# Slice attention's score product in three fp32r products per chunk, from high and low parts

## The diff under test

The transposed rows leave their bank twice: ScalarE writes a rounded copy `xt_h` (fp32r), and VectorE writes the rest, bank minus `xt_h`, as `xt_l`. The weights are split in the same way once, before the main pass. Each chunk's float32 product becomes three fp32r products, high x high, high x low, low x high, into the same bank. VectorE's list of stages gains `lower_turned` at lag 2, ahead of `divide`; TensorE waits for `turned_low` where it waited for `turned_copied`.

```diff
@@ -1197,6 +1197,7 @@
     ctx, sb, sem = phase(k)
     PD = 2 * SD
     W = D + H1
+    FR = mybir.dt.float32r
     with ctx:
         w_fx, w_sl = sb("w_fx", [P, KC, SI]), sb("w_sl", [P, KC, SI])
         w_x_t = sb("w_x_t", [SD, SH, D])
@@ -1210,7 +1211,9 @@
         gat_bias, den = sb("gat_bias", [P, D]), sb("den", [P, NT * H1])
         lifted = sb("lifted", [P, 2, U, D])
         mv = sb("mv", [P, 5, NT])
-        xn, xt = sb("xn", [P, 4, D + 1]), sb("xt", [P, 4, D])
+        xn = sb("xn", [P, 4, D + 1])
+        xt_h, xt_l = sb("xt_h", [P, 4, D], FR), sb("xt_l", [P, 4, D], FR)
+        sl_h, sl_l = sb("sl_h", [P, KC, SI], FR), sb("sl_l", [P, KC, SI], FR)
         soft = sb("soft", [P, 4, SI])
         peak, total = sb("peak", [P, 4, SH]), sb("total", [P, 4, SH])
         soft_t = k.large[:, 0:PAIRS * NP].rearrange("p (i a n) -> p i a n", a=PAIRS, n=P)
@@ -1221,7 +1224,7 @@
         high, mass = sb("high", [PD, PAIRS]), sb("mass", [PD, PAIRS])
         sender = Sender(k, sem)
         S = {n: sem(n) for n in (
-            "bias_loaded", "loaded", "zeroed", "dve_step", "divided", "biased", "rectified", "attended", "counted",
+            "sl_high", "sl_low", "turned_low", "bias_loaded", "loaded", "zeroed", "dve_step", "divided", "biased", "rectified", "attended", "counted",
             "stats_ready", "sqrt_ready", "scaled", "fused", "copied", "bias_out", "bias_in", "w_ready", "normed", "turned",
             "turned_copied", "product", "raised", "lowered", "weighed", "tokens", "soft_turned", "soft_kept", "fixed",
             "mid_pe", "mid_dve", "mid_act", "cut", "result", "added", "peaked", "summed", "whole")}
@@ -1322,6 +1325,8 @@
                         temp[:].unsqueeze(2).to_broadcast([P, SH, SD]), ALU.mult)
                 last.then_inc(S["w_ready"], 1)
                 count_tiles(GROUPS - 1)
+                dve.wait_ge(S["sl_high"], 1)
+                nc.vector.tensor_tensor(sl_l[:], w_sl[:], sl_h[:].bitcast(F32), ALU.subtract).then_inc(S["sl_low"], 1)
                 dve.wait_ge(S["counted"], GROUPS)
                 emit_moments(k, dve, k.stats, mv, S["stats_ready"], S["sqrt_ready"], step)
                 nc.vector.scalar_tensor_tensor(out=mv[:, 2, :], in0=mv[:, 0, :], scalar=-1.0, in1=mv[:, 4, :],
@@ -1357,7 +1362,12 @@
                         in1=total[:, o, :].unsqueeze(2).to_broadcast([P, SH, SD]),
                         op0=ALU.mult, op1=ALU.mult).then_inc(S["cut"], 1)
 
-                staggered(dve, [(divide, 4), (raise_scores, 3)])
+                def lower_turned(i, o):
+                    dve.wait_ge(S["turned_copied"], i + 1)
+                    nc.vector.tensor_tensor(xt_l[:, o, :], k.ps[:, 0, bass.ts(o % 2, D)], xt_h[:, o, :].bitcast(F32),
+                                            ALU.subtract).then_inc(S["turned_low"], 1)
+
+                staggered(dve, [(lower_turned, 2), (divide, 4), (raise_scores, 3)])
 
                 step = Steps(dve, S["mid_dve"])
                 dve.wait_ge(S["tokens"], NT)
@@ -1418,6 +1428,8 @@
 
             @block.scalar
             def _(act):
+                act.wait_ge(S["w_ready"], 1)
+                nc.scalar.copy(sl_h[:], w_sl[:]).then_inc(S["sl_high"], 1)
                 emit_sqrt(k, act, mv, S["stats_ready"], S["sqrt_ready"])
                 act.wait_ge(S["fixed"], 3)
                 act.wait_ge(S["scaled"], 1)
@@ -1434,7 +1446,7 @@
 
                     if not isinstance(i, int) or i >= 4:
                         act.wait_ge(S["product"], i - 3)
-                    nc.scalar.copy(xt[:, o, :], k.ps[:, 0, bass.ts(o % 2, D)]).then_inc(S["turned_copied"], 1)
+                    nc.scalar.copy(xt_h[:, o, :], k.ps[:, 0, bass.ts(o % 2, D)]).then_inc(S["turned_copied"], 1)
 
                 def exponents(i, o):
                     act.wait_ge(S["lowered"], i + 1)
@@ -1469,27 +1481,29 @@
                         nc.tensor.matmul(k.ps[:, c, bass.ts(h, SD)], w_x_t[:, h, bass.ts(c, P)], w_slice[:],
                                          start=True, stop=True)
                 nc.tensor.matmul(k.ps[0:SH, 2, 0:SD], b_x[:], w_slice[:], start=True, stop=True).then_inc(S["fused"], 1)
-                pe.wait_ge(S["w_ready"], 1)
+                pe.wait_ge(S["sl_low"], 1)
                 pe.wait_ge(S["copied"], 1)
 
                 def turn(i, o):
                     pe.wait_ge(S["normed"], i + 1)
 
                     if not isinstance(i, int) or i >= 2:
-                        pe.wait_ge(S["turned_copied"], i - 1)
+                        pe.wait_ge(S["turned_low"], i - 1)
                     for c in range(KC):
                         last = nc.tensor.transpose(k.ps[:, 0, o % 2 * D + c * P:o % 2 * D + (c + 1) * P],
                                                    xn[:, o, bass.ts(c, P)], k.ident[:])
                     last.then_inc(S["turned"], 1)
 
                 def project(i, o):
-                    pe.wait_ge(S["turned_copied"], i + 1)
+                    pe.wait_ge(S["turned_low"], i + 1)
 
                     if not isinstance(i, int) or i >= 2:
                         pe.wait_ge(S["raised"], i - 1)
                     for c in range(KC):
-                        last = nc.tensor.matmul(k.ps[:, 2 + o % 2, :], xt[:, o, bass.ts(c, P)], w_sl[:, c, :],
-                                                start=c == 0, stop=c == KC - 1)
+                        x_h, x_l = xt_h[:, o, bass.ts(c, P)], xt_l[:, o, bass.ts(c, P)]
+                        for n, (x, w) in enumerate(((x_h, sl_h), (x_h, sl_l), (x_l, sl_h))):
+                            last = nc.tensor.matmul(k.ps[:, 2 + o % 2, :], x, w[:, c, :], start=c == 0 and n == 0,
+                                                    stop=c == KC - 1 and n == 2)
                     last.then_inc(S["product"], 1)
 
                 def sum_tokens(i, o):
```

## What the kernel has to compute

```python
# x = layernorm(rows), heads H = 8, D = 64, G = 64
fx_mid = (x @ W_fx + b_fx)   # split in heads
x_mid  = (x @ W_x + b_x)     # split in heads
slice_weights = softmax((x_mid @ W_slice + b_slice) / temp, axis=-1)
slice_norm  = slice_weights.sum(axis=2)
slice_token = einsum('bhnc,bhng->bhgc', fx_mid, slice_weights) / (slice_norm[..., None] + 1e-05)
# small attention among the 64 slices of a head, then
out_x = einsum('bhgc,bhng->bhnc', out_slice, slice_weights)
out   = out_x @ W_out + b_out
```

## Baseline

| what, from the trace of before | us |
|---|---|
| span; PE busy; DVE busy; ACT busy; POOL busy | 2311.4; 1798.5; 1633.9; 656.0; 1417.8 |
| main pass, 960 to 1072: PE busy, DVE busy, ACT busy (of 112) | 105.77, 86.41, 51.88 |
| granted TensorE clock in that stretch (1 is full) | 0.98 |
| score product (L1491) there: 100 passes, mean of one | 0.617 |
| softmax on DVE, 128x512: add bias, maximum, subtract, sum, divide | 0.683, 0.686, 0.691, 0.686, 0.754 |
| a subtraction-like DVE operation 128x256 with one operand in a bank (L2029) | 0.42 |
| POOL's last edge record of this stage starts; DVE still adds results | 1135.84; 1140.40 |

### One profiled run, no edit

One profiled execution on the slowest core, in us unless ns is written; L12 is line 12 of the kernel. 1 busy time (PEld: TensorE's weight loads), 2 busy tenths in 40 slices (PEclk: granted clock), 3 DMA queues, 4 the chain that ended last, 5 costly groups with the idle time before them and its releaser, 6 DMA issues. The chain is left out here.

```text
span 2311.4 us, 42995 instructions
## 1 busy us (share of the span) xinstructions
PE 1798.5 (78%) x10548; PEld 1399.2 (61%) x10549; DVE 1633.9 (71%) x3702; ACT 656.0 (28%) x1314; POOL 1417.8 (61%) x1430
## 2 busy tenths in 40 slices
PE   4978815888898894498886988888887898449993
PEld 2557714666666663366744866666665666439993
DVE  6969984888888885875555877777774666486774
ACT  4410001222122220242012433333333443317761
POOL 1977775777777776777545777777773110017771
PEclk8979956888888886698888999999998989569996
DMA  3122204444444444000023444444433000422225
GB/s 116 37 66 81 64 24 106 113 112 113 112 112 112 113 112 82 6 1 1 1 87 84 104 106 105 105 105 106 105 105 48 0 0 0 135 105 81 86 87 192
DMA packets 218851, 186.76 MB, mean 81 GB/s; under 512 B 153103, under 2 KB 183059, under 8 KB 218520
## 3 DMA queue, kind: packets, MB, share of 16 engines
q0 software_dynamic: 58624, 126.32, 20.0%
q1 hardware_dynamic: 157010, 56.36, 9.9%
q10 hardware_dynamic: 3142, 3.20, 0.4%
HBM read 160.03 MB, written 25.70 MB: 80 GB/s over the span
## 5 line engine op out<-in xcount | busy, mean ns | idle before, releaser
L173 POOL DMA_INDIRECT tab_rec_src<-edge_rec,pos_i x392 | 406.4, 1037 | 164.9 <-issue 123.4
L1737 POOL DMA_INDIRECT p_rows<-tab_msg_rows,p_rec x416 | 397.2, 955 | 159.2 <-issue 159.2
L981 POOL DMA_INDIRECT p_rows<-tab_gat_rows,p_rec x416 | 393.3, 946 | 126.7 <-issue 126.4
L1162 PE MATMUL banks<-p_msg,p_hot 128*128 128x264 f32 x832 | 301.6, 504 | 6.5 <-DVE large L1048 6.3
L1909 PE MATMUL banks<-large,p_hot_t 128*128 x832 | 208.9, 395 | 79.1 <-DVE p_msg L1792 78.2
L1162 PEld LDWEIGHTS banks<-p_msg,p_hot 128*128 128x128 f32 x832 | 176.6, 242 | 93.5 <-DVE large L1048 62.8
L1909 PEld LDWEIGHTS banks<-large,p_hot_t 128*128 128x128 f32 x832 | 152.7, 192 | 132.5 <-issue 114.8
L1792 DVE TENSOR_TENSOR p_msg<-banks,p_rows 128x512 f32<-128x512 f32 x208 | 141.8, 688 | 121.8 <-DMA p_rows<-tab_msg_rows,p_rec 110.2
L1919 PE MATMUL banks<-p_msg,p_hot 128*128 128x257 f32 x832 | 199.7, 382 | 3.3 <-ACT p_msg L1860 3.3
L1048 DVE TENSOR_TENSOR large<-large,banks 128x264 f32 x416 | 177.4, 426 | 30.1 <-PE banks L1162 2.4
L1037 DVE TENSOR_TENSOR p_msg<-p_rows,banks 128x512 f32<-128x512 f32 x208 | 142.1, 683 | 74.6 <-DMA p_rows<-tab_gat_rows,p_rec 74.4
(11 more groups left out here) (519 smaller groups left out, 3884.0 us busy)
## 6 DMA issues: line engine op xcount, KB each, us to landing
p_low<-tab_low_rows SPq DMA_DIRECT2D x14, 896.0 KB
p_rec<-tab_rec_gat SPq DMA_DIRECT2D x416, 9.0 KB
p_rows<-tab_gat_rows,p_rec POOLq DMA_INDIRECT x416, 2.8
p_rec<-tab_rec_src SPq DMA_DIRECT2D x416, 1.0 KB
p_rows<-tab_msg_rows,p_rec POOLq DMA_INDIRECT x416, 2.8
tab_rec_src<-edge_rec,pos_i POOLq DMA_INDIRECT x392
p_w_l<-in_e_w SPq DMA_DIRECT2D x8, 512.0 KB, 7.4
p_w<-in_e_w SPq DMA_DIRECT2D x8, 512.0 KB
```

The lines of the kernel that those rows point to most:

```text
L173: nc.gpsimd.indirect_dma_start(table[0:EP, :], bass.IndirectOffsetOnAxis(ap=k.pos_i[:, c:c + 1], axis=0), k.edge_rec[:, 2 * c:2 * c + 2], ...
L981: nc.gpsimd.indirect_dma_start(rows[:, s, :], None, t["gat_rows"][:, :], bass.IndirectOffsetOnAxis(ap=rec[:, s, 0:1], axis=0)).then_inc(ro ...
L1162: nc.tensor.matmul(k.ps[:, PRODUCTS + n, 0:W], hot[:, c * BATCH + n, :], msg[:, c, n, :], start=True, stop=True).then_inc(multiplied, 1)
L1737: nc.gpsimd.indirect_dma_start(rows[:, s, :], None, t["msg_rows"][:, :], bass.IndirectOffsetOnAxis(ap=rec[:, s, 0:1], axis=0)).then_inc(ro ...
```

## A guess before measuring

VectorE, with ScalarE's exponential, was taken to bound the main pass. About 50 us for the ring and 1 us for the low weights, with TensorE partly at low clock in all 70 us more, gave 2382 us, range 2352 to 2425.

## On the chip

The kernel now needs 2.4% more time.

The changed kernel takes 2368.08 us (median; 2363.7 to 2369.47) against 2310.76 us for the kernel before (four runs of each): a ratio of 1.0245, 95% interval 1.0221 to 1.0269, or 57 us slower. The span of the profiled execution is 2365.8 us (2311.4 before).

What follows compares the result with a forecast made beforehand.

Steps and rivals of the forecast that it cites:

- the ring: Main pass: divide end to copy end, subtraction, next divide form a closed chain; 6.7 us a tile, about 50 us in all.
- the lower clock: Main pass: TensorE idles some 2.7 us per tile and its granted clock falls; step about 7.6 us in the mixed case.
- VectorE bounds the main pass, and TensorE's saving earns nothing.: Main pass: VectorE, with ScalarE's exponential, sets 4.55 us a tile; fp32r saves 0.33 us on TensorE, which does not bound it.
- The added subtraction is not the cost, its wait is.: Main pass, VectorE: the 0.42 us subtraction alone fits the 0.69 us gap, but it waits for ScalarE's copy.
- The case that was named as the strongest on the other side: Main pass: copy early enough, subtraction fits the 0.69 us gap, step stays 4.55 us, kernel 2312 us; within 0.5% given 0.05.
- The end of the stage moves with the main pass.: Small attention behind the main pass: implied, not stated, that it keeps its length; no size given.
- About 1 us for the low weights.: Before the main pass: preparing the low weights, on VectorE's path, adds about 1 us.

## Looking back

### Why the prediction was right, and which of its terms were off

**The main cause** is the place of the new subtraction in VectorE's queue. It stands ahead of the divide of two tiles earlier, and waits for ScalarE's copy of a transpose that TensorE issues last in its step, behind token sums that wait for the previous divide. With only this place changed, so that the subtraction comes last in VectorE's step, the kernel takes 2313.4 us instead of 2368.1: 54.7 of the 57.3 us are gone, while every added operation is still done. With TensorE kept busy by filler transposes, so that its clock stayed full, a step still took 6.5 to 6.7 us for 4.55 before: the ring is the larger part, the lower clock the smaller.

- *VectorE bounds the main pass, and TensorE's saving earns nothing.* Right. With the subtraction last, the six fp32r passes (0.23 us apart) are in place of the float32 product, which was forecast to save 0.33 us of TensorE's time, and the step is 4.56 us, as before; the kernel is 1.0015 times as long as before (1.0003 to 1.0027). Before, VectorE waited 0.69 us per tile, for the exponential alone.
- *The added subtraction is not the cost, its wait is.* Right. One takes 0.42 us. Between divide and scores, where it waits for nothing, it adds 0.34 us a step and the kernel takes 2325.5 us. Placed first it stood idle for 73.1 us in 25 tiles. The Trainium skill, "TensorE: Matmul & The Clock Gate", section "Architectural detail: the array is 16× 32×32, not 1× 128×128", has it that VectorE's queue is strictly first in, first out; the trace agrees: in a round of the changed kernel the exponential was done at 1092.73 (start 1092.10, 0.63 us), and the sums of the divide behind the subtraction began only after it, at 1094.91. The case that was named as the strongest on the other side, a subtraction that fits into the 0.69 us and leaves the kernel at 2312 us, is what the order with the subtraction last gives (2313.4 us), and not what the change gave.
- *The ring (divide, transposes and sums on TensorE, ScalarE's copy, subtraction, next divide) is 6.7 us a tile.* Right to about 0.1 us: 6.5 to 6.7 us where the clock is full, 6.64 on average. With the float32 product back and the subtraction still first, the full-clock step is 6.87 us and the kernel takes 2386.0 us, so the ring does not hang on fp32r. Against the 4.57 us of the kernel with the subtraction last, 22 steps cost 22 x (6.64 - 4.57) = 45 us; forecast were 50, for 23 steps against 4.55.
- *The clock falls with TensorE's idle time.* That it falls was right, how often was not. TensorE idled for 2.54 to 2.81 us a round, where 2.7 were forecast. The forecast had a part of each tile's work at the low clock, steps of 7.6 us, 20 us in all; measured were 16 rounds wholly at full clock and six, in part at the low clock, of 8.0 to 9.6 us, 7.16 us on average. Each of these six begins, after the idle time, with weight transposes of 1.1 us instead of 0.66. With filler transposes that cut the idle time per step from 2.64 to 0.89 us, the granted clock rose from 0.91 to 1.00 and the 22 steps shrank by 11.6 us together, the size of this term. The same page of the Trainium skill, section "A second HAM failure mode: psum-queue depth-cycling", tells of a matmul kernel in which frequent short idles between groups of matmuls make the clock swing between its two levels; the trace agrees, with single passes of 0.39 and of 0.63 us in neighbouring steps.
- *The end of the stage moves with the main pass.* This step, implied and not stated, missed. The small attention behind the pass took 31.3 us after the change and 38.7 before, since its granted clock happened to be 0.84 on average and not 0.61: its first eight transposes took 1.06 us instead of 1.94. That returned 7.4 us, which nobody had reason to count on: it is luck.
- *About 1 us for the low weights.* Right: the first transpose came 2.8 us later, of which 1.6 us had been lost before the stage began. From there to the first divide the changed kernel took another 2.2 us, 11.0 for 8.8, at a granted clock of 0.50; the forecast had no term for it. With the subtraction last this stretch took 8.4 us, so the added work alone does not make it.

Together by the traces: 45 for the ring, 12 for the clock, some 5 ahead of the first divide, less 7 behind the last, is 55 us; the span grew by 54.4. The forecast was 71 us more; the 16 or 17 too much are 8 in the clock, 7 in the small attention and 5 in the ring, less 4 that the start took more. The measured 2368.1 us lies 14 us under the forecast of 2382 and within its range.

### What to carry to other kernels

In a software pipeline, a stage that is new on an engine gets a place in that engine's queue, and its place decides more than its duration: 0.42 us of work cost 0, 0.34 or 2.1 us a step. Before placing it, follow the chain from its input back through the other engines' queues: if it leads, within the same step, to something that stands behind it in its own queue, the step becomes the sum of that chain. The place to look for is a wait that the engine already has, with an input that is already there: here behind the scores, the last stage of VectorE's step, where the wait for the exponential took in the subtraction.

### What the runs showed that was not expected

- The same small attention, which nobody touched, took 38.7 us (before), 31.3 (changed), 35.2 (subtraction last), 37.4 us (with filler), with a granted clock of 0.61, 0.84, 0.71 and 0.63 on average: the higher the clock, the shorter. In all four the clock was still 1.00 in the 5 us before the last divide; it fell at different times after that, and why was not tried.
- Idle times of nearly the same length did not act the same. In the changed kernel, 2.54 to 2.81 us of idle time ahead of the weights was followed by rounds at full clock and by rounds partly at the low clock (6 of 22); with the float32 product and idle times ahead of the weights of 2.54 to 2.83 us, 19 of 22 rounds were partly at the low clock, with a granted clock of 0.82 over the pass. Why the longer busy part goes with more such rounds was not tried.
